# A selective-scan layer with routed experts: state products and levels contract over 32 rows

### What does this kernel compute?

```python
xz = layernorm(x) @ W_in.T                      # x: 8 x 1024 x 128
xi, z = split(xz)                               # 256 channels each
u = silu(causal_conv4(xi) + conv_b)
Bm, Cm = split(u @ W_x.T)                       # 16 states each
delta = softplus(u @ W_dt.T + b_dt)
dA, dB = exp(delta * A), delta * Bm
h_t = dA_t * h_(t-1) + u_t * dB_t               # state: 256 x 16
y_t = h_t . C_t + u_t * D
x = x + (y * silu(z)) @ W_out.T
x = x + shared_experts(layernorm(x)) + routed_experts(layernorm(x)) + layernorm(x)
```

### What was edited?

Two neighbouring chunks (32 rows) are now one pair. The level products and the state products contract over the 32 rows of a pair, and the mask parts only the even chunk of a pair from the odd one: two masked copies of the queries serve all four pairs. Each pair's level products for blocks of 8 and below, and its part of `ys`, go to a PSUM bank of its own. The two `gap` tensors keep the other buffers at their addresses. The order of the level stages in TensorE's list also changes, and VectorE's merges of all four small levels now wait for one semaphore.

```diff
@@ -129,13 +129,14 @@
         UT = [sb(f"UT{k}", [P, C, E]) for k in range(2)]
-        QM = [sb(f"QM{k}", [P, C, P]) for k in range(2)]
+        QM = [sb(f"QM{k}", [P, 2, P]) for k in range(2)]
+        gap0 = sb("gap0", [P, 2 * 6 * P])
         DG = [sb(f"DG{k}", [P, CG, P]) for k in range(G)]
         MT = [sb(f"MT{k}", [P, CG, P]) for k in range(G)]
         QC = sb("QC", [P, LV, HALF]); W = sb("W", [P, C * C * N])
 
         onesm = sb("onesm", [P, P]); tlv = sb("tlv", [P, (LV + 1) * P]); tend = sb("tend", [P, P])
-        msk = sb("msk", [P, 4, CG, HALF]); rowmask = sb("rowmask", [P, C])
+        msk = sb("msk", [P, 4, CG, HALF]); rowmask = sb("rowmask", [P, 2])
         w_in = sb("w_in", [P, 2 * E]); conv_w = sb("conv_w", [P, EH, 4]); conv_b = sb("conv_b", [P, EH])
...
@@ -150,7 +151,8 @@
         KE = sb("KE", [P, 2, C, N]); EX = sb("EX", [P, LV + 1, P])
-        KX = [sb(f"KX{k}", [P, LV, P]) for k in range(2)]; QMK = [sb(f"QMK{k}", [P, LV, C, HALF]) for k in range(2)]
+        KX = [sb(f"KX{k}", [P, LV, P]) for k in range(2)]; QMK = [sb(f"QMK{k}", [P, LV, 2, HALF]) for k in range(2)]
+        gap1 = sb("gap1", [P, 2 * LV * 6 * HALF])
         QF = sb("QF", [P, P])
...
@@ -179,7 +182,7 @@
         SM = pb("SM", [P, 512]); PA = pb("PA", [P, CG, P]); PMW = pb("PMW", [P, 1024])
-        PM = [PMW[:, k * 512:(k + 1) * 512].rearrange("p (a c t) -> p a c t", a=2, c=CG) for k in range(2)]
+        PM = [PMW[:, k * 512:(k + 1) * 512].rearrange("p (a c t) -> p a c t", a=4, c=2) for k in range(2)]
 
...
@@ -529,7 +532,7 @@
                 once(a, p_lq[1], n, 2)
-                for c in range(C):
+                for c in range(2):
                     x = a.activation(QMK[n % 2][:, :, c, :], QC[:], ACT.Copy, scale=rowmask[:, c:c + 1])
...
@@ -742,12 +745,13 @@
                 mk = msk[:, 3 - l].bitcast(mybir.dt.int32).rearrange("p c (k j) -> p (c k) j", j=w)
-                dt = PM[(3 - l) // 2][:, (3 - l) % 2].rearrange("p c (k j) -> p (c k) j", j=w)
-                return v.copy_predicated(o, mk, dt)
+                dt = PMW[:].rearrange("p (q a c t) -> p q a c t", q=2, a=4, c=2)[:, :, 3 - l].rearrange("p q c (k j) -> p q (c k) j", j=w)
+                two = lambda t: t.rearrange("p (q m) j -> p q m j", q=2)
+                return v.copy_predicated(two(o), two(mk), dt)
 
             def merge_p(b, k):
 
-                once(v, p_lp[k], b)
+                once(v, p_lq[k], b)
                 once(v, v_ma[k], b)
...
@@ -790,7 +794,8 @@
                 for h in range(EH):
-                    x = v.scalar_tensor_tensor(U[b % 2][:, h, sl], U[b % 2][:, h, sl], dcol[:, h:h + 1], home(f"y{k}")[:, h * 512:(h + 1) * 512], ALU.mult, ALU.add)
+                    u = U[b % 2][:, h, sl].rearrange("p (q m) -> p q m", q=2)
+                    x = v.scalar_tensor_tensor(u, u, dcol[:, h:h + 1], home(f"y{k}")[:].rearrange("p (q h m) -> p h q m", q=2, h=EH)[:, h], ALU.mult, ALU.add)
                 x.then_inc(v_gate[k], 1)
...
@@ -1049,7 +1053,7 @@
                        "out": (v_x1,), "x2t": (a_x2t,), "lv": (a_e,), "y0": (v_gate[0],), "y1": (v_gate[1],), "lg": (v_lg,), "bcd": (v_g,), "hb": (a_hb,),
-                       "dec": (a_ke, v_x), "la0": (v_ma[0],), "la1": (v_ma[1],), "lp0": (v_mp[0],), "lp1": (v_mp[1],), "lq0": (v_mq[0],), "lq1": (v_mq[1],),
+                       "dec": (a_ke, v_x), "la0": (v_ma[0],), "la1": (v_ma[1],), "lp0": (v_mq[0],), "lp1": (v_mq[1],), "lq0": (v_mq[0],), "lq1": (v_mq[1],),
                        "rk": (v_pos,)}
...
@@ -1129,28 +1133,35 @@
 
-            def levels_a(b, k):
-
-                ps = slot(f"la{k}", b)
+            def levels_a(b, k, q):
+
+                if q == 0:
+                    slot(f"la{k}", b)
+                else:
+                    t.wait_ge(p_lx, 2 * b + k + 1)
                 once(t, a_qk, b)
                 once(t, v_x, b)
-                Xb, Qb, cs = KX[b % 2], QMK[b % 2], slice(k * CG, (k + 1) * CG)
+                Xb, Qb = KX[b % 2], QMK[b % 2]
+                r = slice((2 * k + q) * 32, (2 * k + q + 1) * 32)
                 for l in (6, 5, 4):
                     w = 1 << l
                     for blk in range(P // (2 * w)):
                         s = blk * 2 * w
-                        x = t.matmul(ps[s:s + w, :, s + w:s + 2 * w], Xb[:, l, s:s + w], Qb[:, l, cs, blk * w:(blk + 1) * w], start=True, stop=True)
-                x.then_inc(p_la[k], 1)
-
-            def levels_m(b, k, q):
-
-                ps = slot(f"lp{k}" if q == 0 else f"lq{k}", b)
+                        x = t.matmul(PA[s:s + w, 2 * q:2 * q + 2, s + w:s + 2 * w], Xb[r, l, s:s + w], Qb[r, l, :, blk * w:(blk + 1) * w], start=True, stop=True)
+                x.then_inc(p_la[k] if q else p_lx, 1)
+
+            def levels_m(b, k):
+
+                for q in range(2):
+                    slot(f"lp{k}" if q == 0 else f"lq{k}", b)
                 once(t, a_qk, b)
                 once(t, v_x, b)
-                Xb, Qb, cs = KX[b % 2], QMK[b % 2], slice(k * CG, (k + 1) * CG)
-                for l in (3 - 2 * q, 2 - 2 * q):
-                    x = t.matmul(ps[:, (3 - l) % 2], Xb[:, l], Qb[:, l, cs], start=True, stop=True)
-                x.then_inc((p_lp if q == 0 else p_lq)[k], 1)
+                Xb, Qb = KX[b % 2], QMK[b % 2]
+                for l in (3, 2, 1, 0):
+                    for q in range(2):
+                        r = slice((2 * k + q) * 32, (2 * k + q + 1) * 32)
+                        x = t.matmul(PM[q][:, 3 - l], Xb[r, l], Qb[r, l], start=True, stop=True)
+                x.then_inc(p_lq[k], 1)
 
...
@@ -1158,12 +1169,15 @@
                 once(t, a_qm, b)
-                for cc in range(CG):
-                    c = k * CG + cc
-                    for h in range(EH):
-                        o = ps[:, h * 512 + cc * P:h * 512 + (cc + 1) * P]
-                        t.matmul(o, UT[b % 2][:, c, h * P:(h + 1) * P], MT[k][:, cc], start=True, stop=False)
-                        x = t.matmul(o, HB[:, h * P:(h + 1) * P], QM[b % 2][:, c], start=False, stop=True)
+                for h in range(EH):
+                    for q in range(2):
+                        r = slice((2 * k + q) * 32, (2 * k + q + 1) * 32)
+                        o = (q * EH + h) * 2 * P
+                        t.matmul(ps[:, o:o + 2 * P], HB[r, h * P:(h + 1) * P], QM[b % 2][r], start=True, stop=False)
+                    for q in range(2):
+                        for c in range(2):
+                            o = ((q * EH + h) * 2 + c) * P
+                            x = t.matmul(ps[:, o:o + P], UT[b % 2][:, 4 * k + 2 * q + c, h * P:(h + 1) * P], MT[k][:, 2 * q + c], start=False, stop=(c == 1))
                 x.then_inc(p_y[k], 1)
...
@@ -1240,20 +1254,20 @@
                 if has(s):
-                    levels_a(s, 0)
-                    levels_m(s, 0, 0)
+                    levels_a(s, 0, 0)
+                    levels_m(s, 0)
+                    levels_a(s, 0, 1)
                 if has(s + 1):
                     bcd(s + 1)
                 if has(s):
-                    levels_m(s, 0, 1)
-                    levels_a(s, 1)
-                    levels_m(s, 1, 0)
+                    levels_a(s, 1, 0)
                 if has(s - 1):
                     x2t(s - 1)
+                if has(s):
+                    levels_a(s, 1, 1)
+                    levels_m(s, 1)
                 if has(s + 1):
                     ut(s + 1, 1)
-                if has(s):
-                    levels_m(s, 1, 1)
                 if has(s - 1):
...
@@ -1352,7 +1366,7 @@
         "tend": (idx[:, None] > idx[None, :]).astype(f32), "msk": mk,
-        "rowmask": (idx[:, None] // 16 == np.arange(8)[None, :]).astype(f32),
+        "rowmask": (idx[:, None] // 16 % 2 == np.arange(2)[None, :]).astype(f32),
         "w_in": g["W_in"].T, "conv_w": two(g["conv_w"].reshape(256, 4)), "conv_b": two(g["conv_b"])[:, :, 0],
...
```

More of the change, by code:

```diff
@@ L162, in build @@
         CN = LN1[0:1].rearrange("p c n -> p (c n)")[:, 0:6 * NE].rearrange("p (k n) -> p k n", k=6); CI = idc[0:1].rearrange("p k c -> p (k c)")[:, 0:NE].bitcast(I32)
+        CMP = gap1[0:1, 0:NT * NX].rearrange("p (t e) -> p t e", e=NX)
         TF = KX[0][0:1].rearrange("p l f -> p (l f)")[:, 0:4 * NT].rearrange("p (k n) -> p k n", k=4)
@@ L202, in build @@
         d_x = [sem(f"d_x{k}") for k in range(2)]; d_xr = [sem(f"d_xr{k}") for k in range(2)]
-        (p_xnt, p_bcd, p_dec, p_lv, p_hb, p_out, p_x2t, p_lg, p_rk) = [sem("pe_" + x) for x in "xnt bcd dec lv hb out x2t logits ranks".split()]
-        p_xi, p_z, p_ut, p_la, p_lp, p_lq, p_y = [[sem(f"pe_{x}{k}") for k in range(2)] for x in "xi z ut la lp lq y".split()]
+        (p_xnt, p_bcd, p_dec, p_lv, p_hb, p_out, p_x2t, p_lg, p_rk, p_lx) = [sem("pe_" + x) for x in "xnt bcd dec lv hb out x2t logits ranks levels_even".split()]
+        p_xi, p_z, p_ut, p_la, p_lq, p_y = [[sem(f"pe_{x}{k}") for k in range(2)] for x in "xi z ut la lq y".split()]
```

(1 more changed line is left out.)

### What does the profiler show before the change?

How to read it: one execution, slowest core, us unless ns; L and a number is a source line. 1 busy time by engine, 2 the same in 40 slices (tenths; PEclk the granted TensorE clock), 3 DMA queues, 4 the chain that set the end, 5 groups by cost and what they waited for, 6 DMA issues and landing times.

```text
span 820.6 us, 17016 instructions
## 1 busy us (share of the span) xinstructions
PE 695.7 (85%) x4606; PEld 558.1 (68%) x4606; DVE 571.9 (70%) x1786; ACT 492.2 (60%) x1219; POOL 399.5 (49%) x402
## 2 busy tenths in 40 slices
PE   0799989898989998873199899999999999999980
PEld 0477777677768777773167788888878778767760
DVE  4556989898989797853833556666665555527998
ACT  3779695969696958533054466666666666654430
POOL 0000007464646564667671267777777777740000
PEclk9979999999999999977589999999999999999995
DMA  7310131424141414223936233333333333459992
GB/s 185 81 52 1 52 104 43 145 62 140 43 139 39 143 42 140 69 97 123 353 104 194 75 92 102 102 103 103 102 99 104 102 99 103 138 195 313 322 282 68
DMA packets 118239, 99.61 MB, mean 121 GB/s; under 512 B 14814, under 2 KB 103011, under 8 KB 118018
## 3 DMA queue, kind: packets, MB, share of 16 engines
q1 hardware_dynamic: 105410, 73.23, 30.8%
q0 software_dynamic: 12736, 25.30, 8.9%
HBM read 54.51 MB, written 44.87 MB: 121 GB/s over the span
## 4 chain that ended last, share of the span: by engine, by line
PE 41%; DVE 18%; issue 16%; ACT 10%; POOL 9%; DMA 5%; SPq 2%; DVEq 0%; ACTq 0%; POOLq 0%
POOL dy L413 9%; DVE OQ L1035 5%; PE PMW L1303 5%; PE WD L1295 4%; DVE CA L728 3%; PE WD L1079 3%; PE PA L1216 3%; PE SM L1089 3%; ACT XN L480 2%; PE PMW L1176 2%; PE WD L1208 2%; DMA XQB<-dx2t 2%; PE SM L1295 2%; PE PA L1295 2%; ACT XW L490 2%
## 5 line engine op out<-in xcount | busy, mean ns | idle before, releaser
L406 POOL DMA_INDIRECT dslot<-XW,PU x192 | 196.7, 1024 | 238.0 <-DVE PU L883 181.9
L413 POOL DMA_INDIRECT dy<-YT,XS x206 | 202.5, 983 | 93.6 <-issue 53.1
L1003 DVE COPY WS<-WE 128x642 f32 x206 | 105.8, 514 | 98.1 <-issue 98.1
L1303 PE MATMUL PMW<-WS,HT 128*128 128x128 f32 x824 | 125.7, 275 | 0.0
L644 ACT ACTIVATE XTT<-WD 128x128 f32<-128x128 f32 x206 | 57.1, 278 | 100.5 <-PE WD L1287 100.5
L1303 PEld LDWEIGHTS PMW<-WS,HT 128*128 128x128 f32 x824 | 108.8, 192 | 0.2 <-ACT HT L651 0.2
L1295 PE MATMUL WD<-XTT,WS 128*128 128x128 f32 x416 | 71.4, 295 | 9.3 <-issue 2.3
L1295 PEld LDWEIGHTS WD<-XTT,WS 128*128 128x128 f32 x416 | 55.0, 192 | 28.6 <-issue 26.1
L1009 DVE TENSOR_TENSOR YT<-PMW,WS 128x128 f32<-128x128 f32 x206 | 59.7, 290 | 11.1 <-PE PMW L1303 6.5
L651 ACT ACTIVATE HT<-WD,WS 128x128 f32<-128x128 f32 x208 | 64.6, 366 | 3.6 <-PE WD L1295 3.6
L728 DVE SCALAR_TENSOR_TENSOR CA<-WD,conv_w,CA 128x1023 f32<-128x1023 f32 (+2 forms) x48 | 61.2, 1280 | 7.6 <-ACT CA L442 6.2
(11 more groups left out here) (170 smaller groups left out, 1460.8 us busy)
## 6 DMA issues: line engine op xcount, KB each, us to landing
XS<-dslot SPq DMA_DIRECT2D x206, 64.5 KB, 1.8
YQ<-dy SPq DMA_DIRECT2D x48, 256.0 KB, 4.2
WE<-in_we_dram SPq DMA_DIRECT2D x1, 4815.0 KB, 18.7
XL<-in_x_dram SPq DMA_DIRECT2D x8, 512.0 KB, 4.4
XR<-in_x_dram SPq DMA_DIRECT2D x8, 512.0 KB
dx<-X SPq DMA_DIRECT2D x8, 512.0 KB
dxn<-XW SPq DMA_DIRECT2D x8, 512.0 KB, 3.6
dx2t<-X2T SPq DMA_DIRECT2D x8, 512.0 KB, 3.5
```

The costliest lines, as they stand in the source:

```text
L406: g.indirect_dma_start(dslot.ap(), bass.IndirectOffsetOnAxis(ap=PU[m % 2][:, k, t:t + 1], axis=0), XWB[m % 2][:, k, t, :], None).then_inc( ...
L413: g.indirect_dma_start(dy.ap(), bass.IndirectOffsetOnAxis(ap=XS[j.c % UN][:, P:].bitcast(U32), axis=0), YT[j.c % WN][:], None, bounds_chec ...
L1003: v.tensor_copy(WS[j.c % WN][:], WE[:, e]).then_inc(v_ws, 1)
L1303: x = t.matmul(o_slot(j), HT[j.c % 4][:, h], WS[j.c % WN][:, F + FH + P + h * P:F + FH + P + (h + 1) * P], start=(h == 0), stop=(h == FH - 1))
```

### How fast was the old version?

| what | value |
|---|---|
| time, median of 3 runs | 823.57 us (822.38 to 825.17) |
| time of the profiled execution | 822.43 us |
| its span | 820.6 us |
| PE, matmuls busy | 695.7 us (85%) |
| DVE busy | 571.9 us (70%) |
| ACT busy | 492.2 us (60%) |
| POOL busy | 399.5 us (49%) |

### What was expected?

A step's chain of about 41 us, some 32 on TensorE, the rest ScalarE, loses 1.7 plus 1.4, together 3.1 us; VectorE's load and MKS waits leave about 1.7, some 13 us over seven to eight steps: 811 us (798 to 824).

### Faster or slower?

Run time went up by 6.5%.

| | before | after |
|---|---|---|
| time, median (same chip) | 822.98 us | 871.5 us (870.48 to 878.58) |
| ratio, 95% interval | | 1.0647 (1.0596 to 1.0699) |
| span of the profiled execution | 820.6 us | 870.6 us |
| start of the last sum X (line 837, now 842) | 375.83 us | 431.01 us |
| first product of the shared experts | 409.20 us | 461.87 us |

All of the loss lies in the pipeline. VectorE computes the residual sum X once a step, so the distance between two of its starts is the length of a step. In the steady part it went from 41 us (183.33 to 224.43) to 47.6 us (198.96 to 246.56); the last two steps took 34.8 and 34.5 us before and 42.2 and 46.9 after.

A forecast was written before the change was run, and what follows sets the result against it.

The forecast's parts named there:

- VectorE was busy 41.1 of 45 us: Pipeline step: VectorE's own load, about 37.5 us a step if it never waited, helps cut 3.1 us saved to about 1.7.
- ScalarE's 1.7 us a step: Copy of UT stands behind eight copies QM on the step's chain; two remain, so about 1.7 us leave it.
- TensorE's 1.4 us a step: Level and state products partly run together, saving 1.5 and 0.9 us; doubled large-level instructions and shape changes cost 1 us.
- a pass of 256 columns at 0.216 us: TensorE's products: 128 columns cost 0.11 us, 256 cost 0.216, so old and new passes come out even one after another.
- The way to the other side: TensorE: row groups don't overlap, costing 2.5 us a step against ScalarE's 1.7 won; some 830 us; slower by over 0.3%: 0.14.

### Why was the prediction wrong?

The forecast was 811 us, a step shorter by 1.7 us; the time was 871.5. The main cause of the loss is the new order of the level stages and the waits that came with it. With the order and the waits alone put into the kernel before, every product and copy unchanged, the kernel took 866.5 us against 820.9; the whole change took 871.5 against 823.0. That run moves the stages, joins the waits of the four small levels and joins the release of their banks, and no run parts the three. The 32-row products and their clock add little in that order (ratio 1.065 against 1.056, with intervals that overlap); in a looser one they cost some 10 us.

**The missing term: the order.** The sum priced what ScalarE and TensorE do, and had nothing for the order of the stages, although the diff moves most of the second half's levels behind the transposes of X2 (X2 is the normalised layer output, which feeds the gate's logits), lets VectorE's first merge wait for all four small levels, and holds a bank until the last merge. The forecast noted that VectorE was busy 41.1 of 45 us, and took that as a bound on the gain. It was the place of the loss: an engine so full has hardly a wait to give, and its waits for the large levels, the small levels and the logits came to 7.2 us in one step, where in the steady part it had waited for none of the three. The distance on VectorE from the residual sum (X), which opens the path to the gate, to the sum of the logits grew from 15.7 to 22.7 us, and the rest of the step stayed at 25. The step of 41 us became 47.6, and 47.6 too with the order alone. Of the 6.5 us a step that the order costs, 2.7 are the transposes of X2 and the levels behind them at half the clock, which falls there while TensorE waits for the normalised rows.

**The clock.** The forecast held TensorE's clock at 1.00, as the profile before had it in the steady part. In the changed kernel it falls to 0.50 behind the first half's levels, with TensorE busy throughout, and stays there for some 20 us of each step. With all products read over 128 rows the mean clock is 0.85 to 0.92 in place of 0.77, and the time 864.0 us; what is left of the fall stands behind waits in most steps, but in three it began with TensorE busy. With 32 rows and neighbouring products on the same rows, so that none run together, the clock falls too (0.70 to 0.84, 911.4 us in one run). That kernel and the one over 128 rows take the same 2.05 us for the 16 passes of the first half's small levels, but the products for B, C and delta behind them take 3.77 us after 128 rows, in all but one step, and 5.03 to 7.06, in all but one, on the same 32. So using 32 rows lowers the clock, not the pace. The Trainium skill, "TensorE: Matmul & The Clock Gate", part 1, says that the throttled state is the default and activity releases it; with the order alone the clock fell behind a wait of 2.30 us, which agrees. In the steady steps of the changed kernel no wait stands ahead of the fall, and no run here tells what the gate counts in a product over 32 rows.

Why does so large a fall cost so little here? The normalised rows come 10.6 us after the sum X with the whole change and with the order alone. With the order alone TensorE waits 2.30 us for them; in the changed kernel its slower products fill that time, and the transposes start 10.8 us after X against 10.7. Behind the transposes the changed kernel's levels take 3.1 us, as the small ones run together and a part of the large ones stands ahead, where the other's take 4.8; and its logits take 3.6 us at half the clock, where the other's take 2.0. The two differences cancel. From there to the next X the chain is VectorE's own work. With the waits loosened (the second half's levels ahead of the transposes again, the logits in another bank) they no longer cancel: 846.9 us over 32 rows, 836.7 over 128.

**ScalarE's 1.7 us a step.** The forecast took six of the eight masked copies of the queries (QM) off the chain, 1.7 us, and kept 1.7 us as its net gain. The size of the saving was right and the copies were on the chain, but the net gain took too much of it as time. With the state products and their two copies alone the kernel took 823.2 us against 822.1. TensorE's wait for ScalarE's copy UT went away, and its wait for the masks of the chosen experts (MKS), VectorE's work, took its place in all eight steps. The steady steps won 4.5 us together, 0.9 each, and the last two lost 11.4, with the clock at 0.50 where it had been 0.83.

**TensorE's 1.4 us a step.** The forecast let 7 of the 16 passes of a half's small levels, and one in four of the state products, run beside a neighbour. The mechanism held: products on different rows and banks run together. The 16 passes of a half's small levels took 1.16 us, and 2.05 on the same rows or over all 128. Four passes of state products took 0.63 us on the chain against 0.87 over 128 rows. Against it, the eight passes behind them took 1.09 us in place of 0.89, so 0.8 us a step for four changes of shape, and the large levels of a half took 1.30 us in place of 1.03. The Trainium skill, "TensorEngine Tiling (Array Packing)", key properties, says that tiles work in parallel and that a change of tiling mode drains the engine; both agree with these numbers. One row was read past: the sum put a pass of 256 columns at 0.216 us, while the level products had four of them in 1.06. But none of this came out as a saving, since at half the clock the second half's small levels took 2.08 us and the products for B, C and delta 5.65 in place of 3.67.

**The way to the other side.** The rival named, at some 830 us, was row groups that don't overlap, with costly small products. They overlap. The outcome came from a part of the diff that wasn't weighed at all.

### What carries over to other kernels?

When a diff reorders stages or hands a buffer to other users, write down for each moved stage who waits for it and who must release its bank, and follow that chain once around the pipeline before pricing any instruction. An engine busy at 90% of a step tells how little it can wait, not only how little can be gained. Where products are made narrower, look at the granted clock of the stretch behind them, and of the pipeline's last steps, before counting on the passes that run together.

### What did the runs show of the hardware?

- TensorE's granted clock fell from 1.00 to 0.50 with no idle time in the slice, behind products over 32 rows (156 to 160 us of the changed kernel). With the same instructions over 128 rows the place behind the first half's levels had 1.00 in most steps, and the products for B, C and delta took 3.77 us in place of 5.65.
- With the 32-row levels the clock fell 1.3 us after the start of the products for B, C and delta (at 156.5 us), and was back 21 us later. With 128 rows it fell in three steps with TensorE busy, in one of them 3.5 us after that start (at 157.5 us), and was back 7.5 us later.
- With state products over 32 rows alone the clock was at 1.00 in most of the full pipeline, and at 0.50 from 360 to 380 us, where the kernel before had 0.83 and 1.00.
- Four changes a step from products over 32 rows to products over 128 cost 0.2 us each: eight passes of 128 columns took 1.09 us behind the 32-row products and 0.89 where all used 128 rows.
- Sixteen passes of 128 columns over 32 rows each, in pairs of different rows and banks, took 1.16 us at full clock; on the same rows 2.05 us, just what they took over 128 rows.
